# Gated linear stage: PSUM banks that hold one half (gate or value) of two rows, clipped and multiplied two rows at a time

## The edit

Four banks still serve two pairs of rows, but a pair's gates lie in one bank and its values in another. The clip and the product each take both rows in one instruction of 512 columns, the clipped buffer holds two pairs, and semaphores count pairs. The clip waits for the pair's gates alone (a new semaphore), the product for the clip and the values. TensorE issues gate, wb2, wb1 of one row and then of the other; before, it issued both gates, both wb2, both wb1. Both rows' gates now come from the lower 64-row half and both wb2 parts from the upper.

```diff
-        self.ra = sb("ra", [128, 3, F])
+        self.ra = sb("ra", [128, 2, 2 * F])
-        self.pab = [bank(pb[k], 128, (2, F)) for k in range(4)]
+        self.pga, self.pvb = ([bank(pb[2 * u + h], 128, (2, F)) for u in range(2)] for h in range(2))
...
             for j in range(0, J, 2):
-                upto(pe, S.l_g, NI * J * G + J * m + max(j - 2, 0))
-                two = [(j + r, self.pab[(j + r) % 4], slice(C * r, C * r + C)) for r in range(2)]
-                for n, ps, rows in two:
-                    nc.tensor.matmul(ps[:, 0, :], self.ht[rows, n, :], T.wa[rows, :], start=True, stop=True)
-                for n, ps, rows in two:
-                    nc.tensor.matmul(ps[:, 1, :], self.ht[rows, n, :], T.wb2[rows, :], start=True, stop=False)
-                for n, ps, rows in two:
-                    nc.tensor.matmul(ps[:, 1, :], self.ht[:, n, :], T.wb1[:, :], start=False, stop=True).then_inc(S.l_ab_full, 1)
+                i, u = j // 2, j // 2 % 2
+                upto(pe, S.l_g, NI * J // 2 * G + J // 2 * m + max(i - 1, 0))
+                lo, hi = slice(0, C), slice(C, 2 * C)
+                for r in range(2):
+                    gate = nc.tensor.matmul(self.pga[u][:, r, :], self.ht[lo, j + r, :], T.wa[lo, :], start=True, stop=True)
+                    nc.tensor.matmul(self.pvb[u][:, r, :], self.ht[hi, j + r, :], T.wb2[hi, :], start=True, stop=False)
+                    last = nc.tensor.matmul(self.pvb[u][:, r, :], self.ht[:, j + r, :], T.wb1[:, :], start=False, stop=True)
+                gate.then_inc(S.l_a_full, 1)
+                last.then_inc(S.l_ab_full, 1)
...
-            for j in range(J):
-                act.wait_ge(S.l_ab_full, NI * J * G + J * m + j + 1)
-                upto(act, S.l_g, NI * J * G + J * m + max(j - 2, 0))
-                nc.scalar.activation(self.ra[:, j % 3, :], self.pab[j % 4][:, 0, :], ACT.Relu).then_inc(S.l_relu, 1)
-                if j == 0:
+            for i in range(J // 2):
+                act.wait_ge(S.l_a_full, NI * J // 2 * G + J // 2 * m + i + 1)
+                upto(act, S.l_g, NI * J // 2 * G + J // 2 * m + max(i - 1, 0))
+                nc.scalar.activation(self.ra[:, i % 2, :].rearrange("p (r f) -> p r f", r=2), self.pga[i % 2], ACT.Relu).then_inc(S.l_relu, 1)
+                if i == 0:
                     between()
...
-            for j in range(J):
-                dve.wait_ge(S.l_relu, NI * J * G + J * m + j + 1)
-                v.tensor_tensor(self.g[:, j, :], self.ra[:, j % 3, :], self.pab[j % 4][:, 1, :], ALU.mult).then_inc(S.l_g, 1)
-            dve.wait_ge(S.l_g, NI * J * G + J * (m + 1))
+            for i in range(J // 2):
+                dve.wait_ge(S.l_relu, NI * J // 2 * G + J // 2 * m + i + 1)
+                dve.wait_ge(S.l_ab_full, NI * J // 2 * G + J // 2 * m + i + 1)
+                v.tensor_tensor(self.g[:, 2 * i:2 * i + 2, :], self.ra[:, i % 2, :].rearrange("p (r f) -> p r f", r=2), self.pvb[i % 2], ALU.mult).then_inc(S.l_g, 1)
+            dve.wait_ge(S.l_g, NI * J // 2 * G + J // 2 * (m + 1))
```

More of the change, by code:

```diff
@@ L1038, in __init__ @@
         self.nc, self.T, self.st, self.gn = nc, T, st, gn
-        self.S = sems(nc, ctx, "l_in0 l_in1 l_in2 l_xn l_sqh l_var l_std l_rstd l_ln l_hq l_tr_free l_tr_full l_ab_full l_relu l_fs l_gs l_g "
+        self.S = sems(nc, ctx, "l_in0 l_in1 l_in2 l_xn l_sqh l_var l_std l_rstd l_ln l_hq l_tr_free l_tr_full l_a_full l_ab_full l_relu l_fs l_gs l_g "
                                "l_gq l_o_full l_o_free l_x2 l_out0 l_out1")
```

## The program it belongs to

```python
def _fp8_linear(x, w):
    xq, sx = _quantize_rowwise(x)
    wq, sw = _quantize_rowwise(w)
    return jnp.matmul(xq.astype(f32), wq.astype(f32).T) * sx * sw.T

h = (x2 - mu) * rsqrt(var + eps) * ln_w + ln_b      # 64 channels
ab = _fp8_linear(h, w1)                             # 64 -> 512
a, b = jnp.split(ab, 2, axis=-1)                    # gate 256, value 256
g = jax.nn.relu(a) * b
out = _fp8_linear(g, w2)                            # 256 -> 64

x = x + _L0(_gn(x)); x = x + _L1(_gn(x)); x = x + _L2(_gn(x)); x = x + _L3(_gn(x))
```

## The kernel as it stood

| | |
|---|---|
| time, median of 3 | 6596.71 us (6590.81 to 6600.75) |
| profiled execution: time, span | 6589.84 us, 6588.1 us |
| mean granted TensorE clock | 0.604 |
| busy: PE, VectorE (DVE), GpSimd (POOL), ScalarE (ACT) | 3884.2, 3315.6, 2870.1, 1728.2 us |
| clip l_ra, ScalarE L1219 | 288 x 383 ns |
| product l_g, VectorE L1301 | 288 x 418 ns, 137.3 us idle before them, 110.2 of it for the clip |

### Its profile

The page is one execution under the profiler, slowest core; times in us unless marked ns, Lnnn a source line. Parts: engine busy times, 40 slices in busy tenths (PEclk is TensorE's granted clock), DMA queues, the critical chain, the costliest instruction groups (busy, mean ns, idle before and its releaser), DMA issues. The chain is left out here.

```text
span 6588.1 us, 66879 instructions
## 1 busy us (share of the span) xinstructions
PE 3884.2 (59%) x26416; PEld 3516.1 (53%) x26416; DVE 3315.6 (50%) x4122; ACT 1728.2 (26%) x3401; POOL 2870.1 (44%) x2617
## 2 busy tenths in 40 slices
PE   5862375678734575579744486678754365465333
PEld 4851275678622575568633486567643265365233
DVE  4357533535578434444478544353468734443333
ACT  2124234311233124321233234221224223022000
POOL 0000002534456444544456543543446645556765
PEclk9956555568566555559556555558656655555555
DMA  2830544459333844449433754439632474843332
GB/s 49 176 55 16 78 114 99 113 129 184 78 88 88 164 127 117 110 109 196 92 80 93 138 122 138 116 88 190 133 92 73 102 162 110 173 129 109 106 90 83
DMA packets 864530, 742.19 MB, mean 113 GB/s; under 512 B 667266, under 2 KB 744482, under 8 KB 860866
## 3 DMA queue, kind: packets, MB, share of 16 engines
q1 hardware_dynamic: 739802, 398.02, 30.6%
q0 software_dynamic: 124416, 339.90, 18.4%
HBM read 621.76 MB, written 117.51 MB: 112 GB/s over the span
## 5 line engine op out<-in xcount | busy, mean ns | idle before, releaser
L2074 POOL DMA_INDIRECT e_gb<-corner_table,e_idx x2592 | 2854.9, 1101 | 3685.1 <-DVE e_vw L2135 1733.6
L2135 DVE TENSOR_TENSOR e_vw<-e_gb,e_pc 128x1024 f32<-128x1024 f32 x576 | 756.5, 1349 | 564.3 <-DMA e_gb<-corner_table,e_idx 245.7
L2088 PE MATMUL e_pw<-wk,e_vt 128*128 128x64 f32 x2304 | 493.7, 386 | 617.8 <-ACT e_vt L2112 270.9
L2088 PEld LDWEIGHTS e_pw<-wk,e_vt 128*128 128x128 f32 x2304 | 465.0, 297 | 666.8 <-issue 320.9
L2101 PE MATMUL e_pv<-shifts,e_vw 128*128 128x128 f32 x2304 | 494.2, 386 | 151.6 <-issue 110.7
L2101 PEld LDWEIGHTS e_pv<-shifts,e_vw 128*128 128x128 f32 x2304 | 436.6, 218 | 157.3 <-issue 114.2
L1474 PE MATMUL d_p<-d_wd,d_px 120*96 120x48 f32 x2048 | 344.5, 357 | 157.5 <-DMA d_px<-x_halo 85.5
L496 PE MATMUL b_p<-b_x,b_tt 100*100 100x96 f32 x4096 | 413.7, 260 | 37.1 <-issue 36.5
L1474 PEld LDWEIGHTS d_p<-d_wd,d_px 120*96 120x96 f32 x2048 | 342.7, 258 | 163.4 <-DMA d_px<-x_halo 87.8
L496 PEld LDWEIGHTS b_p<-b_x,b_tt 100*100 100x100 f32 x4096 | 401.0, 178 | 47.3 <-issue 45.8
L2139 DVE TENSOR_TENSOR e_vw<-e_vw 128x1152 f32<-128x1152 f32 x288 | 391.2, 1358 | 9.9
(11 more groups left out here) (308 smaller groups left out, 7330.2 us busy)
## 6 DMA issues: line engine op xcount, KB each, us to landing
b_tt<-zl SPq DMA_DIRECT2D x256, 234.0 KB
b_tt<-zl SPq DMA_DIRECT2D x128, 390.0 KB
e_gb<-corner_table,e_idx POOLq DMA_INDIRECT x2592
d_px<-x_halo SPq DMA_DIRECT2D x32, 1152.0 KB
corner_table<-f_xn SPq DMA_DIRECT2D x128, 288.0 KB
f_xall<-xpad SPq DMA_DIRECT2D x10, 2400.0 KB
d_wd<-zl SPq DMA_DIRECT2D x10, 1890.0 KB
x_halo<-d_xo SPq DMA_DIRECT2D x128, 144.0 KB
```

Source lines behind the costliest of these rows:

```text
L2074: nc.gpsimd.indirect_dma_start(self.gb[k][:, 4 * q:4 * q + 4, :].rearrange("p a c -> p (a c)"), None, T.table[m], off)\
L2088: nc.tensor.matmul(o, self.vt[:, q, :], T.wk[:, q, :], start=(q == 0), stop=False)
L2135: v.tensor_tensor(dst, self.gb[k][:, 4 * k0:4 * k1, :].rearrange("p (k a) c -> p k a c", a=4), bc(w, [128, k1 - k0, 4, C], 3), ALU.mult).t ...
```

## Measured

About level: a run takes 0.34% more time than it did.

The change makes the kernel slower: 6611.86 us against 6590.81 us (medians of 41 runs each), a ratio of 1.0034, 95% interval 1.0026 to 1.0042, or about 21 us.

The account below looks back on a forecast made before the run. TensorE was taken to bound the loop: 0.85 + 4 x 0.12 = 1.33 us a pair, 0.25 us more. Between 36 us (half clock) and 10 us (full), 25 us was chosen: 6622 us, range 6590 to 6646, slower 0.6.

Parts of the forecast that it names:

- TensorE sets the pace in the loop: In one image's loop of nine pairs, PE starts a pair every 1.08 us at half clock, waiting for no one.
- each turn costs about 0.12 us: On TensorE, each change between 64-row and 128-row weights loses about 0.12 us; four a pair instead of two: 0.25 us more.
- Wider operations save only on engines that wait: Clip and product: 512-wide product 0.69 us against 0.75 for two, activation 0.59 against two of 0.38, on waiting engines.
- the forecast's way to not slower: Turning costs nothing more; earlier clip and wider operations save 0.1 us a pair: 6583 us; same 0.27, faster 0.13.
- The forecast put the cycle over two buffers at 1.2 us a pair: PE, clip and product in the loop, about 1.0 + 0.6 + 0.75 us, with two buffers 1.2 us a pair, below PE's 1.33.
- The loop lies on the path: The loop's added time reaches the total: VectorE works in program order and the row maximum needs all products.
- 36 us if all at half clock, 10 us if all at full: Sixteen images of nine pairs: 144 x 0.25 = 36 us at half clock, 144 x 0.07 = 10 us at full.
- half clock prevails: In the sixteen loops, half clock is the more common, so the loss lies toward 36 us; 25 us taken.
- The price at full clock: In the loop, PE goes from 0.67 to about 0.9 us a pair, the cycle to about 1.0, some 0.07 us more.
- Some of it hides behind other waits: Part of the loops' added time is covered by other waits; 25 us was taken, no size given for this part.

## Afterwards

### Why the prediction was right

The main cause of the measured slowdown is the new order of the matmuls. At half clock (granted clock 0.50) TensorE spends 1.31 us on a pair of rows instead of 1.08, because it changes four times a pair, not twice, between weights of 64 rows and of 128 rows; such a change is called a turn here. The loop that forms, clips and multiplies the nine pairs of an image waits for it, and there are 16 such loops. The kernel went from 6590.81 to 6611.86 us, 21 us more (ratio 1.0034, 1.0026 to 1.0042). The forecast was 25 us more, 6622 from the 6596.71 us known then.

- *TensorE sets the pace in the loop, and each turn costs about 0.12 us.* Right. The sum was four passes (matmuls of 256 columns, two on opposite halves counted as one) of 0.21 us and four turns, 1.33 us; measured 1.31. With the turns brought back to two and the wide operations kept, the time was 1.0011 of the kernel before (0.9998 to 1.0024). With the new order kept and the clip and product narrow again, it was 1.0043 (1.0027 to 1.0060). The two intervals do not meet. With no turns but six passes, all over 128 rows (which changes the values computed), a pair took 1.28 us at half clock, so four turns cost about as much as two passes. There a matmul that adds to what the one before it wrote starts 0.21 us after it, in the banks of the change; so the extra 0.12 us comes with the change between 64 and 128 rows, not with the sum or the banks. The Trainium skill, on the page "TensorEngine Tiling (Array Packing)" under "Key Properties", says that changing the tiling mode, and not just the tile, drains TensorE. The trace is in keeping with it: matmuls on either side of a turn start 0.33 us apart where a pass takes 0.21, and the 128-row load begins only 0.32 us after the 64-row matmul has started; when TensorE is empty the trace does not show.
- *Wider operations save only on engines that wait.* Right. The wide product took 0.69 us against 0.75 for two; VectorE was busy 9.7 us less and idle 32.9 us more. Going back to narrow ones in the new order changed a loop without a gather from 12.86 to 12.77 us, so the 0.1 us a pair that wide operations were to save in the forecast's way to not slower was not there. The forecast put the cycle over two buffers at 1.2 us a pair, below TensorE's 1.33: in the trace a pair's first gate and the end of its product lie 2.40 us apart (574.55 to 576.95), which is 1.20 us with two buffers.
- *The loop lies on the path.* Right. The 16 loops, from first matmul to end of last product, grew from 197.6 to 220.9 us, 23.3 us, against 21 us of the whole program.
- *36 us if all at half clock, 10 us if all at full; half clock prevails.* Incomplete: both bounds take the same clock before and after, and the forecast missed that the clock would also be lower after the change. After it 15 of 16 loops run at 0.50, where before the four loops of the first group had a mean of 0.69 to 0.82. For one of these: at half clock to its end the old loop would take about 1.39 + 8 x 1.10 + 0.75 = 10.9 us (first gate to first product, eight steps of 1.08 and 1.12 us alternately, the last two products), an estimate from its own rows, against the 10.28 that it took. Of the 2.58 us that it lost, about 1.9 are then the order at a given clock and 0.7 the clock that did not rise. The price at full clock, 0.07 us a pair for the longer cycle, did not come into play with the change, but the run without turns bears it out: late in its loop, at full clock, a pair took 1.01 us on average (0.90 and 1.12 alternately), where two pairs of the old loop took 1.87 us, 0.94 each (the forecast had no row for this old cycle):

```profile
579.57 1.54 DVE L1301 TENSOR_TENSOR l_g<-l_ra,l_p 128x256 f32<-128x256 f32 x4 [0.33 <-ACT l_ra L1219]
581.44 1.54 DVE L1301 TENSOR_TENSOR l_g<-l_ra,l_p 128x256 f32<-128x256 f32 x4 [0.33 <-ACT l_ra L1219]
```

- *Some of it hides behind other waits.* Right, and this is why 23 us came of 36: the four loops without a gather lost 2.7 us each, more than the nine times 0.25 us of the forecast, but the twelve beside gathers only 1.05 us each. In the one pair of such loops that was compared, the old one had waits of its own that the slower TensorE now covers. In the old kernel's first such loop, TensorE stood still for over 2 us (first fence below, to 1872.95); in the new one it lost some 0.6 us at its worst, with a step of 0.94 us between starts, where 0.33 is usual (second fence):

```profile
1870.55 0.39 PE L1140 MATMUL l_p<-wb,l_ht 128*128 128x256 bf16 x2
1872.95 0.40 PE L1136 MATMUL l_p<-wa,l_ht 64*128 64x256 bf16 x2 [2.01 <-issue]
```

```profile
1878.42 0.39 PE L1139 MATMUL l_p<-wb,l_ht 128*128 128x256 bf16 x1
1879.36 0.39 PE L1137 MATMUL l_p<-wa,l_ht 64*128 64x256 bf16 x1 [0.55 <-DVE l_g L1303]
```

That 25 us came so near to 21 is in part luck. It was chosen between the two bounds and not added up, and what it left out pulls both ways: the clock that did not rise adds about 0.7 us to a loop without a gather, and the waits beside gathers hide more than half of the forecast's 2.25 us a loop.

What stays open: where those waits beside the gathers come from was not traced, and why two turns with wide operations end at 1.0011 and not at 1.0000 or below is only partly shown (each second pair waits 0.16 us for its buffer, and its clock in the first group's loops is 0.50 to 0.60); the interval there includes no difference. Why the clock stays down with four turns a pair is open too.

### What to carry to other kernels

Before making the consumers of a PSUM bank wider, see whether they or TensorE set the pace: here VectorE waited 0.33 us a pair while TensorE ran at half clock, and fewer, wider instructions gained nothing. A new order of matmuls has a price on TensorE that no instruction count shows: keep 64-row matmuls together and 128-row matmuls together, and count the turns between them from the gaps between starts (0.33 us against 0.21 for a pass). The same banks and wide operations with two turns instead of four got most of the loss back (1.0011 of the time before, not 1.0034). Where half-row matmuls stand between full ones, running them on all rows may cost no more (1.28 us a pair against 1.31), if the other rows can be made to add nothing, which the run that measured this did not do.

### What the runs showed of the hardware

A turn cost about the same at either clock: at half clock 0.33 - 0.21 = 0.12 us, and at full clock, in the kernel before, the last 128-row matmul of a pair and the first 64-row one of the next start 0.22 us apart (1870.01 to 1870.23) where a pass takes 0.11.

The granted clock differed between kernels that the profile shows busy on TensorE throughout or nearly so, in the same loop of the second image. With four turns a pair, TensorE counts as busy for 12.86 of 12.86 us and stays at 0.50. With two turns and wide operations it is busy for 11.55 of 11.55 us, again at 0.50, and in the next image's loop it reaches a mean of 0.60. With no turns and six full passes a pair it goes to full clock within the loop, mean 0.82 (9.90 of 11.01 us busy). What in the new order holds the clock down was not tested by itself.
